# Where VectorE's sums of a new projection weight stand among its evacuations

## What was changed

`dve_head_sums` becomes a generator that gives control back behind each of its five sums. `dve_projections` starts it behind product k = 2 of the same groups and takes one sum behind each of the products 2 to 6. The wait for the weight's first half so stands behind product 2 and that for the second half behind product 3; before, both stood behind product 3. The two weights at the start are summed in one go as before. Where a token sum belongs to the same product, the head sum goes first.

```diff
     v.wait_ge(S.w_in[2 * j], 16 * (pair + 1))
     v.tensor_tensor(out=ws[:, 2], in0=w[:, 0], in1=w[:, 1], op=ALU.add).then_inc(S.w_sum, 1)
+    yield
     v.wait_ge(S.w_in[2 * j + 1], 16 * (pair + 1))
     v.tensor_tensor(out=ws[:, 1], in0=w[:, 2], in1=w[:, 3], op=ALU.add).then_inc(S.w_sum, 1)
+    yield
     v.tensor_tensor(out=ws[:, 0], in0=w[:, 0], in1=w[:, 3], op=ALU.add)
+    yield
     v.tensor_tensor(out=w[:, 1], in0=w[:, 1], in1=w[:, 3], op=ALU.subtract)
+    yield
     v.tensor_tensor(out=w[:, 2], in0=w[:, 2], in1=w[:, 0], op=ALU.subtract).then_inc(S.w_sum, 1)
+    yield
 
@@ dve_projections
-    dve_head_sums(v, S, M, 0, 0)
-    dve_head_sums(v, S, M, 0, 1)
+    for part in range(2):
+        for _ in dve_head_sums(v, S, M, 0, part):
+            pass
+    heads = iter(())
...
         dve_term(v, S, M, p)
         g, k = TERMS[p]
-        if k == 3 and GROUPS[g] in HEAD_SUMS:
-            dve_head_sums(v, S, M, *HEAD_SUMS[GROUPS[g]])
+        if k == 2 and GROUPS[g] in HEAD_SUMS:
+            heads = dve_head_sums(v, S, M, *HEAD_SUMS[GROUPS[g]])
+        if k >= 2:
+            next(heads, None)
         gc, upto = token_sums_after(p)
```

## What the kernel has to compute

```python
x = query.transpose(1, 0, 2).reshape(sq * b, h)            # 4 batches, 4096 tokens, h = 2048
mixed = (x @ Wqkv.T).reshape(sq, b, nh, 3, hn)             # 16 heads of 128
q, k, v = mixed[..., 0, :], mixed[..., 1, :], mixed[..., 2, :]
attn = softmax(q @ k.T / sqrt(hn));  ctx = attn @ v        # by batch and head
x = layernorm(query + ctx @ Wproj.T + bproj)
# then: h = silu(gate) * up with 4-bit weights, y = h @ w_down, RMS norm, residual, layernorm
```

## Baseline

| | before |
|---|---|
| median of 3 runs | 3940.19 us (3939.35 to 3940.31) |
| profiled run, its own time | 3936.0 us |
| span of the slowest core in the trace | 3934.4 us |
| PE busy (matmuls) | 3814.4 us, 97% |
| DVE (VectorE) busy | 2389.0 us, 61% |
| ACT (ScalarE) busy | 1491.1 us, 38% |
| the chain that ended last | PE 92%, DVE 3%, issue 2%, DMA 1%, ACT 1% |

### Profiler output for the unedited kernel

The page is one execution under the profiler, slowest core; times in us unless marked ns, Lnnn a source line. Parts: engine busy times, 40 slices in busy tenths (PEclk is TensorE's granted clock), DMA queues, the critical chain, the costliest instruction groups (busy, mean ns, idle before and its releaser), DMA issues.

```text
span 3934.4 us, 82946 instructions; the slowest of 8 cores (3928.7 to 3934.4 us)
## 1 busy us (share of the span) xinstructions
PE 3814.4 (97%) x31397; PEld 2470.8 (63%) x31809; DVE 2389.0 (61%) x3712; ACT 1491.1 (38%) x1808; POOL 214.3 (5%) x406
## 2 busy tenths in 40 slices
PE   6999999998999999999999999999999999999998
PEld 5888888887888888888654444444444444444443
DVE  4577777777777777753147666666122686665036
ACT  1255666665666666666942221112000121221001
POOL 1100000000000000000000000000000000000010
PEclk9999999999999999999999999999999999999999
DMA  8766776868667677653635422222458242223474
GB/s 132 128 135 137 151 142 142 156 124 176 135 149 154 131 156 144 149 104 59 140 108 189 175 88 86 86 86 99 153 167 266 98 146 100 86 97 114 154 245 162
DMA packets 306728, 536.07 MB, mean 136 GB/s; under 512 B 181664, under 2 KB 204192, under 8 KB 280224
## 3 DMA queue, kind: packets, MB, share of 16 engines
q1 hardware_dynamic: 258816, 329.83, 26.9%
q0 software_dynamic: 43920, 179.33, 26.0%
q10 hardware_dynamic: 3600, 21.50, 1.3%
HBM read 564.13 MB, written 115.34 MB: 173 GB/s over the span
## 4 chain that ended last, share of the span: by engine, by line
PE 92%; DVE 3%; issue 2%; DMA 1%; ACT 1%; POOL 0%; DVEq 0%; ACTq 0%; POOLq 0%
PE pS L595 14%; PE pJ L489 14%; PE pC L545 11%; PE pS L526 10%; PE pJ L480 10%; PE pC L595 8%; PE pS L667 8%; PE pJ L595 6%; PE pJ L567 6%; PE pC L667 3%; PE pJ L667 3%; DMA x<-xc 1%; PE pJ L688 0%; PE pC L688 0%; ACT P L803 0%
## 5 line engine op out<-in xcount | busy, mean ns | idle before, releaser
L803 ACT ACTIVATE P<-pS 128x1024 bf16<-128x1024 f32 x1024 | 1029.3, 1026 | 381.8 <-PE pS L526 375.0
L545 PE MATMUL pC<-KV,P 128*128 128x129 bf16 x8192 | 635.6, 221 | 8.0 <-DVE ctxg L1104 6.9
L545 PEld LDWEIGHTS pC<-KV,P 128*128 128x128 bf16 x8192 | 533.1, 98 | 56.5 <-issue 12.5
L526 PE MATMUL pS<-Q,KV 128*128 128x512 bf16 x1718 | 537.9, 380 | 21.6 <-issue 1.8
L667 PE MATMUL pS<-wd,hffnT 128*128 128x512 bf16 x1382 | 303.5, 379 | 1.4
L1283 DVE BATCH_NORM_STATS2 statY<-y 128x6 f32<-128x512 f32 x60 | 40.7, 691 | 370.6 <-ACT y L870 370.6
L489 PE MATMUL pJ<-x,ws 128*128 128x256 bf16 x1536 | 214.5, 275 | 39.2 <-DMA x<-xc 18.9
L667 PEld LDWEIGHTS pS<-wd,hffnT 128*128 128x128 bf16 x1408 | 137.7, 98 | 166.2
L863 ACT ACTIVATE slo<-tu 128x512 bf16<-128x512 f32 x88 | 55.4, 630 | 470.9 <-DVE tu L1265 470.9
L489 PE MATMUL pJ<-x,w 128*128 128x256 bf16 x1536 | 219.7, 273 | 10.9 <-DVE t L1031 5.0
L489 PE MATMUL pJ<-xs,w 128*128 128x256 bf16 x1536 | 218.4, 273 | 8.4 <-DVE v L1042 7.0
(11 more groups left out here) (178 smaller groups left out, 5802.3 us busy)
## 6 DMA issues: line engine op xcount, KB each, us to landing
x<-xc POOLq DMA_DIRECT2D x256, 512.0 KB, 10.4
wraw<-wraw_scr SPq DMA_DIRECT2D x88, 1024.0 KB, 4.8
wd<-wdn_scr SPq DMA_DIRECT2D x173, 512.0 KB, 3.5
wraw_scr<-bits SPq DMA_DIRECT2D x44, 1024.0 KB, 10.4
wdn_scr<-bits SPq DMA_DIRECT2D x44, 512.0 KB, 6.2
T<-xrows SPq DMA_DIRECT2D x16, 1024.0 KB, 8.8
h_scr<-T ACTq DMA_DIRECT2D x16, 1024.0 KB, 6.8
res<-h_scr POOLq DMA_DIRECT2D x16, 1024.0 KB, 9.1
```

The source lines that it names most:

```text
L526: mm = t.matmul(M.pS[n % 2][:, h * 512:(h + 1) * 512], M.keys(s, l, kt), M.Q[s % 2][:, l, qc * 512:(qc + 1) * 512], start=True, stop=not e ...
L545: mm = t.matmul(M.pC[:, o:o + 129], M.P[n % 3][:, h * 512 + qt * 128:h * 512 + (qt + 1) * 128], M.values(s, l, 2 * p + h), start=(p == 0 a ...
L803: a.activation(out=M.P[n % 3][:], in_=M.pS[n % 2][:], func=AF.Exp, bias=0.0, scale=NORM).then_inc(S.exp_done, 1)
```

## Timing with the edit

About level: a run takes 0.2% less time than it did.

The changed kernel takes 3934.32 us (median of 23 runs) against 3940.7 us (23 runs) of the kernel before: 6.4 us less, ratio 0.998 with an interval of 0.9972 to 0.9988. The profiled runs stood closer together than the medians, 3936.59 us after and 3936.0 us before, so single spans aren't compared here. A second number is used beside the slowest core's time: the mean of the eight cores' spans in a run, and of that the median over the runs. It fell from 3933.6 to 3927.9 us on one chip, 5.7 us; single runs of one kernel spread over 1 to 4 us in it.

A forecast was written before the change was run, and what follows sets the result against it. TensorE was taken to bound the kernel, stopping only for PSUM banks not yet evacuated. The terms 1.5 - 0.6 + 2.8 = 3.7 us took 3940.2 to 3936.5 us, range 3932.5 to 3941.

The forecast's parts named there:

- That only waits are to be won: Sums only move and VectorE loses no work; four TensorE waits, 8.3 us in all, and a little clock can be won.
- The block's length: Five sums ahead of product 4's evacuation on VectorE were taken as about 3.4 us, at 0.68 us a sum.
- The first block: Wait of 1.52 us at 44.40 us, product 6 waiting for product 4's evacuation: 1.5 us counted as won.
- The second block: Wait of 3.07 us at 902.83 us: nothing won, VectorE idles for a token load until 901.12; about 0.6 us cost behind.
- The third block: At 922.72 us one sum and an unpacking piece stay ahead of the evacuation: about 1.8 of 2.42 us won.
- The fourth block: Wait of 1.33 us: nothing counted, since weight loads run until about 934 us and the second sum would wait for them.
- The clock: TensorE regains about 1 us of clock at 922.72 us; eight matmuls behind the 3.07 us wait took 1.76 against 1.03.

## Afterwards

### Why the prediction was right, and where it was not

The prediction had 3936.5 us with a range of 3932.5 to 3941 us; 3934.3 us was measured, 6.4 us below the kernel before where 3.7 were forecast.

The main cause: VectorE made five sums of a new weight in one block of 3.1 us ahead of its evacuation of product 4 out of one of the two PSUM banks, and TensorE's product 6 needs that bank. It did so at four places of the run, near 44, 900, 920 and 935 us. With one sum behind each product, TensorE's waits at the four places and behind them fell by 3.5 us on average over the cores, from 11.4 to 7.8 us, and the work it loses to the lower clock, estimated as (1 - granted clock) x span, by 2.0 us, from 14.3 to 12.3 us; the mean span of the cores fell by 5.7 us. With the three late blocks alone handed out the kernel took 3934.5 us against 3940.1 us, with the first alone 3938.8 us. With about 2.6 us added to each whole block it took 3956.0 us.

- That only waits are to be won, four of them, and nothing from VectorE's work: right. VectorE was busy 2389 us before and after.
- The block's length, taken as 3.4 us from five sums of 0.68 us: the sums start 0.60 us apart, and the block took 3.1 us. The four waits were read from the trace, so the sum doesn't hang on it.
- The first block, counted with 1.5 us: the wait went as said, but a new one of 0.30 us came for the last sum, which now stands behind product 6, and with this block alone handed out the mean of the cores fell by 0.1 us only. Where the other microsecond went wasn't settled; it is no more than the spread of single runs, 3931.1 to 3934.8 us in that mean.
- The second block, counted with nothing, and 0.6 us of cost behind it: near enough in sum, as the waits of this place grew by 0.3 us in all, but the reason, a token load whose date doesn't move, held on half of the cores. On four cores VectorE, done with its sum, idled for the load of the next tokens (3.35 us on core 0, until 900.3 us); on the other four the wait of 2.1 us went altogether. Against that, every core got a wait of 1.03 us (0.19 on average before) for an evacuation that now has a sum ahead of it, and one of 2.1 where it was 1.8 us on average: 1.2 us of cost in place of the 0.6 us, against 0.8 us won. Left whole, with the other three handed out, this block made no difference: 3934.0 us. The prediction read core 0 alone, with its 3.07 us; on the other seven cores of the kernel before the wait was 2.1 to 2.2 us, and six of them had 2.09 us to the hundredth, and VectorE idled for the load on none of them.
- The third block, counted with 1.8 us of 2.42: 1.97 us came, down to 0.45 us.
- The fourth block, counted with nothing because the weight's load was thought to run until about 934 us, so that a wait for sums would become one for the load: this is the step that failed. The wait of 1.58 us at the two products fell to 0.81 us. The DMA engines were busy until 934 us, but with something else. The trace of the kernel before by queue (packets, MB, share of the 16 engines' time), core 0 from 929.5 to 934.5 us; q0 is GpSimd's queue, which brings weights and tokens, and q1 stores the unpacked feed-forward weights:

```profile
q1 hardware_dynamic: 848, 1.54, 83.0%
...
q0 software_dynamic: 4, 0.01, 0.9%
```

  The weight was in by about 929.5 us. With the block whole and one product earlier the sum on core 0 waited for it until 929.3 us; the changed kernel wants it at 930.75 us. The forecast wait for the load did come on the four cores without the late token load, which are ahead there: VectorE waited 0.66 to 1.27 us for the weight, but TensorE felt it on two of them only, with 0.2 and 1.0 us. The Trainium skill says that DMAs of all issuing engines run on the same 16 DMA engines and interleave (DMA: Bandwidth & Descriptors, "Issuing engines are not separate DMA queues"); the trace agrees, with 83.0% and 0.9% of the same engines' time in one stretch, so a busy share without its queue dates no load.
- The clock, counted with about 1 us: 2.0 us. With the longer block 8.9 us more of waiting cost 7.9 us more of clock. The one row that the forecast had for it was of the eight matmuls behind the longest wait, 1.76 in place of 1.03 us, but the lower level (1.2 in place of 2.4 GHz) holds on behind the next matmuls and comes after short waits too: on core 0 of the changed kernel the granted clock was 0.50 from 908.4 to 913.8 us, behind waits of 2.21 and 1.03 us, and seven matmuls there took 1.70 us where seven at the full level took 0.93 us.

Undersized, then, were the fourth place (0 in place of 0.8 us) and the clock (1 in place of 2 us); oversized, by what its own run gave, was the first. That these partly cancel was luck. That the sums start one product earlier is not the cause by itself: whole and one product earlier, the blocks gave 3938.0 us. What the earlier start adds when the sums are handed out wasn't measured apart, and neither were the third and fourth block one by one: their shares are read from the waits.

### What to carry to other kernels

Work that nobody waits for yet should not stand as one block ahead of work that frees a double-buffered bank: put it in pieces no longer than the slack behind each evacuation, and look whether a load holds the same engine there, since there the pieces bought nothing. Ask for the clock too: 3.5 us less of TensorE's waiting gave back 2.0 us of it here, and 8.9 us more cost 7.9 us. Read a load's landing from its own queue or from the instruction that waits for it, and read a wait on all cores: near 900 us the slowest core waited for a load ahead of the evacuation, and the other seven of the kernel before didn't.

### What the runs showed that was not expected

The clock's price of a wait isn't fixed. Behind the wait of 3.12 us on core 0 of the changed kernel eight matmuls took 1.03 us, at the full level (granted clock 1.00 from 902 to 905 us), and the lower one came some 6 us later; behind one of 2.59 us on core 2 the same eight took 1.78 us, and behind 2.09 us in the kernel before anything from 1.03 to 1.63 us. With the whole blocks one product earlier TensorE waited more in the late stage (10.8 against 8.8 us) and yet lost less work to the clock over the run (11.3 against 13.8 us). The Trainium skill (TensorE: Matmul & The Clock Gate, "What's actually happening") has a monitor of TensorE's recent activity set the level, with a window that runs free of the kernel; the spread over cores with the same wait agrees with it.
